# A two-layer graph network on eight cores: longer rings, packs in two thirds of the room, loads of SyncE in the slot table, input norms on GpSimd

### What does this kernel compute?

```python
h = relu(layernorm(x));  x = x + L0(h, adj)      # masked attention, 12 heads of 32
h = relu(layernorm(x));  x = x + L1(h, adj)      # two graph layers
# L0: q, k, v = h@Wq+bq, h@Wk+bk, h@Wv+bv        (512 nodes, 384 features)
#     s = q k^T / sqrt(32) + beta*adj ; s = where(adj > 0, s, -9e15) ; out = softmax(s) v
# L1, twice: a = softmax(h h^T / sqrt(384)) ; d = a*adj ; attn = d / (sum(d) + 1e-10)
#     ctx = triu(attn)@(h@Wl+bl) + diag(attn)*(h@Ws+bs) + tril(attn)@(h@Wr+br)
#     h = relu(layernorm(ctx)*g + beta')
```

### What was edited?

It makes the ring of turned tiles `pt` 8 long (it was 6) and that of score tiles `sp` 7 (5). `q_pack` and `k_pack` hold two groups of heads instead of three, so the third waits until the first group's scores are made, and each holds four copies of 32 rows instead of three, with the low-by-low term added. ScalarE's first DMAs are now the two constants, then tile 3 of x and the first part of the key weight; SyncE issues tiles 0 to 2. SyncE's later loads (mixing weights, spills, packs, masks, second graph, rows, adjacency) follow slots of their own. Ten of the sixteen input normalisations are done by GpSimd. The slots, lags and the divisions of work between engines are new throughout; the place of `co`, ScalarE's scaling of the constants, is among them.

```diff
-PT_RING = 6
-SP_RING = 5
+PT_RING = 8
+SP_RING = 7
+PACK_RING = 2
-COPIES = 3
+COPIES = 4
-put("co", 0, -108.8)
+put("co", 0, -25.2)
-put("h1", 0, -88.3, -86.1, -34, -23.3)
+put("h1", 0, -84, -51.2, -27.4, -19.1)
-put("qk", 0, -16.5, -11.8, 3.1, 5.4, 8, 11.8)
+put("qk", 0, -14.1, -13.3, -1.4, 4.4, 8.3, 11.2)
-put("v", 0, -8.9, -5.4, -5.4, 1.1)
+put("v", 0, -10.8, -10, -0.5, 1.5)
-put("wl", 0, -108.9, -1.3, 10.7, 17.4, 21.9, 27, first=3)
+put("x1", 0, -422.6)
+put("wl", 0, -118.4, -85.4, -69.2, -55.9, 2.2, 10.3, first=3)
+put("rw", 0, 95.9)
+put("sl", 1, -22.9, -1.4, 22.5, 22.5, 92.4, 95.7)
+put("pk", 1, -11, 29.9, 46.8, 101.3, 122.6, 123.3)
+put("ad", 0, 100.5)
+put("ad", 1, 246.7)
+put("mm", 1, 36.6, 39.6, 39.7, 75)
...
+POOL_NORMS = {(0, 4), (0, 5), (0, 7), (1, 0), (1, 1), (1, 2), (1, 3), (1, 4), (1, 5), (1, 7)}
-POOL_BLOCKS = {(0, 1), (0, 5), (0, 6), (0, 7), (1, 2), (1, 3), (1, 4), (1, 6), (1, 7)}
+POOL_BLOCKS = {(0, 0), (0, 1), (0, 3), (0, 4), (0, 5), (0, 6), (0, 7), (1, 2), (1, 4), (1, 5), (1, 7)}
-        q_pack = sb("q_pack", [COPIES * HD, H, N], F16)
+        q_pack = sb("q_pack", [COPIES * HD, PACK_RING * G, N], F16)
...
+        def normalise_input(eng, engine, done, norm, b, t):
+            eng.wait_ge(ln_inv[norm], T * b + t + 1)
+            if norm == LN1 and b or norm == LN2 and b == 0:
+                eng.wait_ge(filled["h1"], T * (b if norm == LN2 else b - 1) + t + 1)
+                if norm == LN2:
+                    eng.wait_ge(filled["h1"], B * T)
+            elif norm == LN2:
+                wait_both(eng, fin, POOL_SUMS, T, b - 1, t)
+            engine.tensor_scalar(xn[:, t, :], x_res[:, b, t, :], ln_mv[:, norm, t, 0:1], ln_rs[:, norm, t:t + 1],
+                                 ALU.subtract, ALU.mult).then_inc(done, 1)
...
-                h = G * m + g
+                h = G * (m % PACK_RING) + g
...
-            for t in range(1, T, 2):
-                nc.scalar.dma_start(x_res[:, 0, t, :], by_tile(x, 0)[:, t, :]).then_inc(x_loaded[t], 16)
             nc.scalar.dma_start(col_t[:, :, :], cols).then_inc(const_dma, 16)
             nc.scalar.dma_start(beta_t[:, 0:1], beta).then_inc(const_dma, 16)
+            nc.scalar.dma_start(x_res[:, 0, T - 1, :], by_tile(x, 0)[:, T - 1, :]).then_inc(x_loaded[T - 1], 16)
+            nc.scalar.dma_start(staged(WK)[:, :, FIRST], weight_source(WK)[:, :, FIRST]).then_inc(
+                w_loaded[stage_of(WK)], 16)
...
                 sp_q.wait_ge(spilled[b][w][m], 16)
+                if m >= PACK_RING:
+                    sp_q.wait_ge(scored, UNITS + G * T * (m - PACK_RING + 1))
-                for r, half in enumerate((0, 0, 1) if w == 0 else (0, 1, 0)):
+                for r, half in enumerate((0, 0, 1, 1) if w == 0 else (0, 1, 0, 1)):
...
-            for t in range(0, T, 2):
+            for t in range(T - 1):
                 sp_q.dma_start(x_res[:, 0, t, :], by_tile(x, 0)[:, t, :]).then_inc(x_loaded[t], 16)
```

More of the change, by code:

```diff
@@ L99, in put @@
         SLOTS[kind, b, first + k] = slot
-put("co", 0, -108.8)
-put("la", 0, -196.1, -151.9, -123.5, -90, 44.4, 47.6, 52.3, 53, 69.8, 71, 72.3, 75.8, 89.9, 91.5, 96.7, 97.8)
-put("lb", 0, -124.2, -103.1, -89, -41.7, 48.2, 50, 53.9, 55.7, 70.4, 71.1, 73.9, 77.3, 91.8, 93.3, 100.3, 106.6)
-put("h1", 0, -88.3, -86.1, -34, -23.3)
-put("wm", 0, -50.2, -29.4)
-put("wm", 0, 9.8, 16, 19.4, 26, 33, 37.7, first=3)
-put("wr", 0, -10.9, -7.1)
-put("qk", 0, -16.5, -11.8, 3.1, 5.4, 8, 11.8)
-put("wv", 0, -64.3)
@@ L111 @@
-put("mk", 0, -58.4, -37.4, -0.8, 5)
-put("v", 0, -8.9, -5.4, -5.4, 1.1)
-put("wl", 0, -108.9, -1.3, 10.7, 17.4, 21.9, 27, first=3)
[L114 to L140, removed]
+put("co", 0, -25.2)
+put("la", 0, -258.2, -126.3, -91.3, -89.4, 45.2, 50, 55.9, 55.9, 68.8, 71.5, 72.5, 73.2, 89.9, 91.8, 93.9, 95.1)
+put("lb", 0, -102.7, -91.2, -87.5, -37.9, 45.8, 50, 55.9, 57.3, 69.5, 71.5, 74.6, 76.8, 92.3, 92.3, 97.8, 103.6)
@@ new lines @@
+put("h1", 0, -84, -51.2, -27.4, -19.1)
+put("wm", 0, -34.5, -34.5)
+put("wm", 0, 11.7, 19.2, 23.5, 30.1, 34.1, 51, first=3)
+put("wr", 0, -10.8, -7)
+put("qk", 0, -14.1, -13.3, -1.4, 4.4, 8.3, 11.2)
+put("wv", 0, -80.1)
+put("mk", 0, -70.4, -61.2, -41.1, -31.7)
+put("v", 0, -10.8, -10, -0.5, 1.5)
[4 more added lines that the diff above has]
+put("pk", 1, -11, 29.9, 46.8, 101.3, 122.6, 123.3)
@@ new lines @@
+put("ad", 0, 100.5)
+put("ad", 1, 246.7)
+put("mm", 1, 36.6, 39.6, 39.7, 75)
+put("la", 1, 5, 7.2, 7.3, 11.6, 92.7, 95.4, 102.7, 112, 135.8, 141.6, 141.7, 154.5, 191.1, 196.2, 212.7, 217.5)
+put("lb", 1, 8.7, 10.3, 12.8, 18.1, 93.1, 98.8, 107.4, 114.9, 138.7, 143.8, 144.8, 155.3, 201.8, 208.6, 227.5,
+    251.3)
+put("h1", 1, 11.8, 12.7, 16.1, 16.1)
+put("v", 1, 47.7, 48.7, 50.1, 52.6)
+put("mk", 1, 41.4, 41.6, 44.2, 45.9)
+put("qk", 1, 20.4, 24.9, 29.2, 31.3, 36.2, 41.4)
+put("pv", 0, 6.4, 10.9, 15.9, 19.2, 23, 27.3, 33.3, 34.9, 39, 42.4, 47.1, 49.7)
@@ new lines @@
+put("ot", 0, 9.2, 14.8, 18.4, 24.1, 26.7, 27.5, 33.6, 39, 44.3, 46.1, 52.8, 55.2)
+put("xt", 0, 51.2, 55.2, 56.2, 57.7, 71, 73.1, 77.5, 78.1)
+put("pv", 1, 55.4, 60.5, 66.8, 69.3, 74.3, 74.7, 78, 85, 87.3, 91.4, 94.9, 106.6)
+put("ot", 1, 58.7, 68.3, 68.5, 72.9, 75.3, 81.6, 82.9, 88.8, 88.8, 94.8, 99.6, 110.4)
+put("xt", 1, 94.8, 106.8, 115.4, 117.1, 142.3, 147.8, 155.3, 156.5)
+put("pr", 0, 55.9, 56.2, 57.5, 58, 60, 60.7, 60.7, 61.8, 62.7, 63.8, 64.2, 65.3, 74.9, 77.3, 77.3, 78.5, 80.9,
+    83.5, 83.6, 83.6, 83.7, 85.3, 85.6, 87.3)
@@ new lines @@
+put("u", 0, 58.2, 58.4, 58.6, 60.4, 79.2, 79.4, 79.9, 81.1)
+put("ex", 0, 59.6, 60, 62.8, 63.3, 82.5, 82.5, 83.5, 85.6)
+put("wt", 0, 60.9, 64.2, 65.1, 66.8, 84.5, 84.6, 86.5, 88.9)
+put("cx", 0, 67, 70.6, 71.6, 72.8, 88.3, 90.1, 93.2, 94.3)
+put("fo", 0, 92.5, 95.1, 101, 111)
+put("pr", 1, 99.8, 101.5, 110.9, 114.1, 116, 116, 117.9, 119.7, 128, 130.6, 130.6, 133.8, 147.5, 154.9, 155.2,
+    155.3, 156.4, 156.8, 162.9, 163.6, 170.1, 171.9, 171.9, 177.3)
+put("u", 1, 123, 123, 123, 123, 160.2, 160.9, 160.9, 160.9)
@@ L143 @@
+put("ex", 1, 126.1, 127, 130.9, 131.7, 161, 161.4, 163.8, 174.8)
+put("wt", 1, 131.8, 132.2, 133.8, 137.7, 169.4, 174.4, 176.3, 178.4)
+put("cx", 1, 134.1, 139.9, 140.7, 145.7, 178.2, 194.9, 211.4, 215.8)
+put("fo", 1, 199.8, 199.8, 242.9, 331.3)
+put("en", 1, 129.8, 129.8, 134.4, 160.8, 164.3, 169.5, 172.8, 177.3)
 LAGS = {
[4 rows of a table removed]
[4 rows of a table added]
 }
@@ L187, in arrange @@
     global ORDER, BANKS, SLOT_RANGE
-    ORDER = {engine: in_slots(engine) for engine in ("pe", "act", "dve", "pool")}
+    ORDER = {engine: in_slots(engine) for engine in ("pe", "act", "dve", "pool", "sp")}
     every = [n for order in ORDER.values() for n, _ in order]
@@ L194 @@
 arrange()
-VECTOR_TAKES = [{0, 9, 13, 15, 17, 20, 22, 25, 28, 32, 35, 39, 41}, {7, 10, 20, 28, 31, 39}]
-ACT_DIVIDES = {(1, 0), (1, 1), (1, 2), (1, 3), (1, 4), (1, 5), (1, 6)}
-POOL_BLOCKS = {(0, 1), (0, 5), (0, 6), (0, 7), (1, 2), (1, 3), (1, 4), (1, 6), (1, 7)}
-POOL_MASKS = {(0, 0), (0, 1), (0, 2), (0, 3), (1, 0), (1, 2), (1, 3)}
-POOL_SUMS = {(0, 0), (0, 1), (0, 2), (1, 0)}
-VECTOR_HIGH = {(0, 0), (0, 2), (0, 3), (0, 4), (0, 5)}
+VECTOR_TAKES = [{4, 11, 13, 18, 21, 26, 29, 31, 34, 36, 41, 46}, {4, 8, 9, 13, 29, 30}]
+ACT_DIVIDES = {(1, 0), (1, 1), (1, 2), (1, 4), (1, 5), (1, 6), (1, 7)}
+POOL_NORMS = {(0, 4), (0, 5), (0, 7), (1, 0), (1, 1), (1, 2), (1, 3), (1, 4), (1, 5), (1, 7)}
+POOL_BLOCKS = {(0, 0), (0, 1), (0, 3), (0, 4), (0, 5), (0, 6), (0, 7), (1, 2), (1, 4), (1, 5), (1, 7)}
+POOL_MASKS = {(0, 0), (0, 1), (0, 2), (0, 3), (1, 1), (1, 2), (1, 3)}
+POOL_SUMS = {(0, 0), (0, 1), (0, 2), (1, 0), (1, 1)}
+VECTOR_HIGH = {(0, 0), (0, 1), (0, 2), (0, 4)}
 def pieces_to(per, b, k):
@@ L243, in build @@
         w16 = sb("w16", [P, 3 + MATS * LAYERS, C, 2, D], F16)
-        q_pack = sb("q_pack", [COPIES * HD, H, N], F16)
-        k_pack = sb("k_pack", [COPIES * HD, H, N], F16)
+        q_pack = sb("q_pack", [COPIES * HD, PACK_RING * G, N], F16)
+        k_pack = sb("k_pack", [COPIES * HD, PACK_RING * G, N], F16)
         qk_split = sb("qk_split", [P, 2, 2, N], F16)
@@ L349, in build @@
         ln_out = [sem(f"ln_out{k}") for k in range(NORMS)]
+        ln_out_pool = [sem(f"ln_out_pool{k}") for k in range(CTX)]
         relued = sem("relued")
@@ L411, in wait_staging_read, with by_pool, wait_norm @@
                 eng.wait_ge(rest_lo[j], 1)
+        def by_pool(norm):
+            return {(b, k - T * norm) for b, k in POOL_NORMS if k // T == norm}
+        def wait_norm(eng, norm, b, t):
+            if norm in (LN1, LN2):
+                wait_both(eng, (ln_out[norm], ln_out_pool[norm]), by_pool(norm), T, b, t)
+            else:
+                eng.wait_ge(ln_out[norm], T * b + t + 1)
+        def normalise_input(eng, engine, done, norm, b, t):
[8 more added lines that the diff above has]
+                                 ALU.subtract, ALU.mult).then_inc(done, 1)
         def mask_block(engine, t, above):
@@ L454, in piece @@
                         warm(WARM_BETWEEN)
```

(58 more changed lines are left out.)

### What does the profiler show before the change?

How to read it: one execution, slowest core, us unless ns; L and a number is a source line. 1 busy time by engine, 2 the same in 40 slices (tenths; PEclk the granted TensorE clock), 3 DMA queues, 4 the chain that set the end, 5 groups by cost and what they waited for, 6 DMA issues and landing times.

```text
span 307.1 us, 7224 instructions; the slowest of 8 cores (303.6 to 307.1 us)
## 1 busy us (share of the span) xinstructions
PE 286.4 (93%) x2566; PEld 189.2 (62%) x2566; DVE 251.4 (82%) x693; ACT 178.1 (58%) x428; POOL 144.7 (47%) x194
## 2 busy tenths in 40 slices
PE   6499999999999999999999999999999989999980
PEld 2364666656666776767667767776664655665650
DVE  3668899988996895998788968989885798859796
ACT  1335889978898765477547637766633271216400
POOL 4499868624586462132402230337485025521681
PEclk9989999999999999999999999999999999999997
DMA  6995102367465100000000000030011000000002
GB/s 155 290 335 172 61 0 80 113 167 222 91 229 156 51 3 0 2 3 1 2 0 2 0 2 1 3 137 2 29 40 40 0 0 2 1 2 0 3 19 83
DMA packets 11395, 19.21 MB, mean 63 GB/s; under 512 B 1248, under 2 KB 7648, under 8 KB 11232
## 3 DMA queue, kind: packets, MB, share of 16 engines
q1 hardware_dynamic: 9920, 14.81, 15.6%
q0 software_dynamic: 864, 3.54, 4.0%
q10 hardware_dynamic: 576, 0.40, 0.6%
HBM read 15.60 MB, written 3.15 MB: 61 GB/s over the span
## 4 chain that ended last, share of the span: by engine, by line
PE 77%; DVE 12%; POOL 3%; DMA 3%; issue 2%; ACT 1%; ACTq 0%; POOLq 0%; DVEq 0%
PE ps L439 28%; PE ps L445 20%; PE ps L522 9%; PE ps L482 8%; PE ps L495 6%; PE ps L550 3%; PE ps L537 3%; DMA beta_t<-in_beta 3%; DVE u_sb L847 1%; DVE sp L706 1%; POOL wd L415 1%; POOL h L982 1%; DVE xn L766 1%; DVE u_sb L836 1%; PE ps L488 1%
## 5 line engine op out<-in xcount | busy, mean ns | idle before, releaser
L439 PE MATMUL ps<-w,ht 128*128 128x384 f16 x432 | 75.9, 326 | 0.1
L591 ACT ACTIVATE sp<-sp,neg_max 128x512 f32<-128x512 f32 x96 | 69.1, 722 | 6.4 <-DVE neg_max L706 6.2
L706 DVE CUSTOM_DVE_ANT_0 sp<-ps,maskb 128x512 f32<-128x512 f32 x96 | 64.2, 684 | 9.0 <-PE ps L550 6.8
L445 PE MATMUL ps<-ident,sp 128*128 128x128 f32 x384 | 58.0, 277 | 1.1 <-issue 0.5
L439 PEld LDWEIGHTS ps<-w,ht 128*128 128x128 f16 x432 | 42.0, 98 | 25.9 <-issue 0.5
L603 ACT ACTIVATE pt<-ps 128x512 f32<-128x512 f32 x77 | 45.7, 595 | 18.3 <-PE ps L445 16.6
L982 POOL TENSOR_TENSOR h<-hf,h 128x384 f16<-128x384 f32 x32 | 29.5, 930 | 55.7 <-ACT h L662 55.7
L445 PEld LDWEIGHTS ps<-ident,sp 128*128 128x128 f32 x384 | 44.1, 141 | 14.5 <-issue 7.7
L995 POOL TENSOR_TENSOR x_res<-x_res,o_n 128x128 f32<-128x128 f32 x24 | 11.0, 462 | 38.0 <-DVE o_n L826 37.8
L662 ACT ACTIVATE h<-hf 128x384 f16<-128x384 f32 x32 | 16.5, 520 | 18.6 <-DVE hf L875 18.6
L522 PE MATMUL ps<-h,wt 128*128 128x384 f16 x144 | 26.7, 326 | 0.0
(11 more groups left out here) (95 smaller groups left out, 505.0 us busy)
## 6 DMA issues: line engine op xcount, KB each, us to landing
maskb<-in_adj SPq DMA_DIRECT2D x8, 256.0 KB, 8.4
adj_mix<-in_adj SPq DMA_DIRECT2D x2, 1024.0 KB, 6.4
row_t<-in_rows SPq DMA_DIRECT2D x1, 1920.0 KB, 18.3
adj_mix<-in_weights POOLq DMA_DIRECT2D x3, 576.0 KB, 5.8
u_sb<-in_weights POOLq DMA_DIRECT2D x3, 576.0 KB, 4.6
out<-x_res SPq DMA_DIRECT2D x8, 192.0 KB, 1.9
q_pack<-heads SPq DMA_DIRECT2D x9, 128.0 KB, 3.0
k_pack<-heads SPq DMA_DIRECT2D x9, 128.0 KB, 3.1
```

What stands on the lines that cost most here:

```text
L439: last = nc.tensor.matmul(dst, left(c, a), right(c, b), start=(n == 0), stop=(n == len(terms) - 1))
L445: last = nc.tensor.transpose(dst[:, nodes(j)], src(j), ident[:, :])
L591: nc.scalar.activation(sp[:, r, :], sp[:, r, :], ACT.Exp, bias=neg_max[:, n:n + 1], scale=-1.0, accum_out=z_att[:, n:n + 1]).then_inc(expe ...
L706: nc.vector.tensor_tensor_reduce(sp[:, r, :], ps[:, bank, :], maskb[:, t, :], -SCORE_SCALE, BIG, ALU.add, ALU.min, neg_max[:, n:n + 1]).th ...
```

### How fast was the old version?

| | before |
|---|---|
| time, median of 3 | 308.61 us |
| profiled execution, its own time | 308.84 us |
| its span on the slowest core | 307.1 us |
| spans of the 8 cores | 303.6 to 307.1 us |
| TensorE busy | 286.4 us (93%) |
| VectorE busy | 251.4 us (82%) |
| ScalarE busy | 178.1 us (58%) |
| GpSimd busy | 144.7 us (47%) |
| chain that ended last: TensorE, VectorE, GpSimd, DMA | 77%, 12%, 3%, 3% |

### Did it help?

Change in run time: +1.6%.

| | before | after |
|---|---|---|
| time, median | 308.27 us (4 runs) | 313.44 us (4 runs) |
| ratio to before | | 1.0157, 95% interval 1.0111 to 1.0204 |
| profiled execution, its own time | 308.84 us | 313.21 us |
| its span on the slowest core | 307.1 us | 311.4 us |
| spans of the 8 cores, mean | 305.0 us | 310.1 us |

The account below looks back on a forecast made before the run. TensorE was taken to bound the kernel from about 14 us on, so time must come from the two ends: 308.6 - 0.3 (middle) - 2.0 (start) - 0.5 (clock) - 0.3 (end) = 305.5 us, range 302.8 to 308.6 us.

Parts of the forecast that it names:

- the price of the GpSimd norms: Near the end, slower GpSimd norms ahead of graph 1's triangle product may cost 0.5 us.
- the whole middle: TensorE is full from 100 to 140 us, so longer rings and faster `pt` supply fill nothing; 0.3 us gain given.
- the prediction's term for the end: 240 to 260 us: one GpSimd triangle product fewer may win 0.8 us, slower norms cost 0.5 us; net 0.3 us gain.
- 2.0 us from loading the constants first: At the start, constants sent first and scaled behind three conversions win half of TensorE's 4.1 us idle time, 2.0 us.
- 0.5 us of clock: After the start, a shorter pause gives back a third of the 1.5 us that the 0.86 clock costs: 0.5 us.
- The other way out: Rows loaded behind graph 1's last mask could land 5 us late, giving 310.5 us; slower by over 0.5% had chance 0.10.
- Four copies of 32 rows: In the scores, the fourth copy lengthens the contraction, not the 512 columns, so nothing was counted for it.

### Why was the prediction wrong?

**The main cause.** Ten of the sixteen input normalisations went to GpSimd, where one takes 1.65 us against 0.48 us on VectorE, and in the new slots they and other work of GpSimd stand in front of what TensorE needs next. With only those ten norms moved, the kernel before became 3.3% slower (319.6 us, ratio 1.0329), TensorE waiting 7.7 us for them on the slowest core. With the slots and shares of before on the four computing engines, norms on VectorE, and the new rings, packs, copies and order of the first loads kept, SyncE loading the masks ahead of the adjacency, it took the time of before (ratio 0.9988, 0.9957 to 1.0018). The change as a whole measured 1.0157, half of what the norms cost in the old slots. Of its own added idle time of 5.0 us, two edits on norms alone took away 3.1 us.

**The step that failed: the price of the GpSimd norms.** The prediction gave them one term, 0.5 us near the end, and 0.3 us of gain to the whole middle, because TensorE was full there. TensorE's mean idle time rose by 5.0 us:
- 1.6 us at 40 to 60 us. Graph 1's last first norm stood on GpSimd behind a weight split of 3.6 us. With two norms ahead of that split the idle time there fell from 1.9 to 0.5 us; together with graph 1's three second norms back on VectorE this brought the kernel to 1.0076 of before (1.0056 to 1.0097), and the idle time to 21.5 us.
- 0.9 us at 220 to 240 us. The last norm before graph 1's second stage took 1.66 us on GpSimd where VectorE had taken 0.49. With those three norms back on VectorE the idle time was 1.0 us again. The prediction had 0.5 us for such norms; a single one costs 1.2 us more on GpSimd.
- 1.3 us at 100 to 120 us, from the new slots: three mask builds of 3.9 us lie on GpSimd almost back to back with a norm of 1.65 us, and VectorE waits 1.5 us for a sum behind them. The chain of waits runs through them (lines 983 to 989 are a mask build):

```profile
99.20 1.62 POOL xn L445
100.90 1.94 POOL hs L983
...
103.70 1.28 POOL maskb L989
...
105.44 0.57 DVE ln_st L783
```

  Putting the mask builds at their old slots made this wait longer (6.8 us of idle time from 80 to 120 us), so the reading of the queue is argued and a cure was not found.
- 0.9 us behind 280 us and 0.3 us at 240 to 260 us. With slots, shares and norms of before, and the new buffers, both were within 0.1 us of before, so they do not come from the buffers. Graph 1's three second norms back on VectorE took 0.3 us off the first; what makes the rest was not tried.

The other part of the prediction's term for the end, 0.8 us to win at 240 to 260 us by one triangle product fewer on GpSimd, did not come either: the mean idle time there went from 1.5 to 1.8 us.

**"The middle is full, so nothing can happen there."** TensorE was busy 40.00 of 40.00 us from 100 to 140 us, and the prediction took from that that longer rings would win nothing. That part was right: with slots, shares and norms of before, the new rings left the idle time of 25 to 220 us at 1.8 us, as before. The inference was one-sided. A full engine cannot gain, but it can lose, and 2.8 us of the 5.0 were lost between 40 and 120 us. GpSimd of the slowest core, busy 10.1 of 20 us at 100 to 120 us before, was busy 16.3 us there after.

**The start: 2.0 us from loading the constants first, and 0.5 us of clock, did not come.** The constants no longer held up ScalarE, whose first conversion of a turned input began at 7.3 us instead of 11.1 on the slowest core, but TensorE's mean idle time in the first 25 us went from 6.3 to 6.6 us; from 7 to 14.2 us it stayed at 2.6 us. On the slowest core TensorE waited 2.7 us for VectorE's parts of the turned inputs and 2.1 us for the value weight. The chain of the kernel after starts with

```profile
3.16 10.14 DMA u_sb<-in_weights
...
13.37 1.17 POOL u_sb L962
...
14.60 1.14 POOL w L964
...
15.83 2.37 POOL w L966
...
18.34 1.76 PE ps L474 x8
```

The value weight lands at 13.3 us and is split on GpSimd until 18.2 us; before, the split ended at 19.0 us and TensorE of the slowest core had other products until then. Over the eight cores this wait rose from 0.6 to 1.0 us. The granted clock of the slowest core from 14.2 to 25 us was 0.84, against 0.86; the mean of the eight cores was 0.98 against 0.96, and TensorE's busy time, 285.5 us on average, did not change. There was also less to win than the prediction took: it went by the slowest core, where TensorE idled 4.1 us from 7 to 14.2 us and the clock stood at 0.86 after it; the mean idle time was 2.6 us, and five of the eight cores had the full clock.

**The other way out, that the rows land 5 us late: did not happen.** The load was issued at 95.4 us, about where the prediction put it, took 12.8 us on the slowest core, and so landed 7.6 us ahead of its first reader at 115.8 us. No row of the waits names it: TensorE's mean idle time from 120 to 220 us was 0.3 us, and 0.2 us before. A late load did stop a kernel, but another one: with the slots of before, and four-copy packs ahead of the masks as in the old order of loads, the masks came late and cost 5.3 us of idle time (ratio 1.026), and mask loads put first took that away. The changed kernel already loads the masks ahead of the adjacency.

**Four copies of 32 rows cost nothing on TensorE**, as predicted: a score of graph 1 took 379 ns, against 381 with three.

### What carries over to other kernels?

Before work goes to an idle engine, price it there and read that engine's queue ahead of it: an engine that is 47% busy and works in order can still hold the full one, through whatever stands in front of the piece that is needed next. A slot table and its assignment of engines are one object; undo a part of it alone and the run can measure the mismatch (three of five such runs came to 1.035 to 1.046), so exchange the table whole and vary one load or one piece from there. Read what a stretch can win from the mean of all cores, not from the slowest one.

### What did the runs show of the hardware?

GpSimd's price for one tensor with scalars is not set by the number of columns. The norm (subtract, multiply; 384 columns) takes 1.65 us. These are the mask's two steps in the kernel before, both on 512 columns, and then the first step on VectorE. The first step compares and multiplies, the second multiplies twice.

```profile
L960 POOL TENSOR_SCALAR hs<-maskb x7: 1917/1928/1932, 19.1 to 109.7; 128x512 f32<-128x512 f32 x7
L963 POOL TENSOR_SCALAR maskb<-maskb,beta_t x7: 691/692/695, 21.1 to 111.7; 128x512 f32<-128x512 f32 x7
L727 DVE TENSOR_SCALAR hs<-maskb x1: 421/421/421, 95.1 to 95.1; 128x512 f32<-128x512 f32 x1
```

The Trainium skill, page "GPSIMD Engine Reference", section "Engine selection", puts GpSimd's elementwise work with one input at roughly line rate. The norm, at 3.4 times VectorE's time in the kernel after, and the first step, at 4.6 times, are far from that, and the measurement decides. The pair of operations is the likely reason, but the two steps also differ in what they write and in their scalars, so this is argued. A norm on VectorE that began beside a 2.37 us instruction of GpSimd took 2.58 us instead of 0.48.
